# Gate logits multiplied inside the second normalisation, a scan-based routing on raw logits, and the whole token scatter inside the projections

## The chip, the cores and the metric

The kernel runs on one core of a Trainium2 chip. Its engines are TensorE (PE: matrix products and transposes; PEld: its weight loads), VectorE (DVE), ScalarE (ACT), GpSimd (POOL) and SyncE (SP, which here only issues transfers). SBUF is the on-chip memory, PSUM the accumulators of TensorE. The metric is the device time of one execution in microseconds (us).

## The reference, cut to what matters

Two layers over 4096 tokens of 256 features. Each normalises x, computes a branch s and a gate g, and returns x + s * silu(g). The first layer (a state space model with a linear gate) lies ahead of the change. In the second, s is an attention over 13 power-of-two offsets with a depthwise convolution of 7 taps and a linear attention beside it; g is a mixture of 32 experts, four per token, with a shared expert:

```python
scores = jax.nn.softmax(xf @ Wg, axis=-1)              # 4096 tokens x 32 experts
weights, indices = jax.lax.top_k(scores, TOP_K)
C = CAP_FACTOR * P // E                                # 2048 pairs per expert at most
for e in range(E):
    pos = jnp.nonzero(pair_expert == e, size=C, fill_value=P)[0]
    ...
    xg = xf[tok]
    out = swiglu(xg, W1[e], W2[e], W3[e]) * w[:, None]
    y = y.at[tok].add(out)
z = swiglu(xf, Ws1, Ws2, Ws3)
```

So for every (token, choice) pair the kernel needs its rank among the pairs of the same expert. The rank gives a slot in a table of 160 tiles of 128 slots (`SLOTS`); the token's row is written there, the experts run over the slots two tiles at a time (80 groups), and the results are gathered back.

## The kernel before, in words

The program is a sequence of stages; each is one block with an instruction stream per engine, and all engines meet at the border between two stages. Engines execute their streams in order; semaphores tie them together. `link` makes VectorE (or POOL) wait for its own last instruction. The stages that matter here:

`stage_mix0` ends the first layer and does the second normalisation. In its last loop (L958 to L966 on VectorE, L902 to L910 on ScalarE, L915 to L926 on TensorE) eight blocks of 512 tokens are scaled into `XN`, turned by TensorE in two halves (`f_tp`) and copied by VectorE and ScalarE into `XT`, which holds features on partitions and, per feature half, 32 tiles `j` of 128 tokens. SP stores the rows to `xn1` in DRAM.

`stage_projections_and_routing` has several parts at once.
- Logits: TensorE multiplies the gate weights with four tiles of `XT` at a time (L1120), ScalarE copies the 32 x 512 result to SBUF (L1220), TensorE turns it back tile by tile (L1126).
- First loop: for each of 32 tiles TensorE makes queries and values (L1147) and turns the values (L1136); ScalarE copies queries, values and turned values out (L1229, L1234, L1224); POOL copies the values into `V` (L1100).
- Routing, on VectorE beside the first loop: softmax (L1288 to L1297, the exponential on ScalarE after tile 4, L1239), the eight largest and their indices (L1299, L1302), one-hot tables per choice (L1308), a running count over the 32 tiles by doubling (L1316 to L1319), its totals `sa`; TensorE adds them over partitions when it is past tile 21 (`COUNT_AFTER`, L1153 to L1157); then tile starts per expert by doubling (L1332 to L1337), one-hot tables once more to pick each pair's slot (L1344 to L1347), the slot indices `SIDX` (semaphore `routed`), the weights `WK`, the gather indices `GIDX`, the expert of each tile `EXP` (semaphore `settled`).
- Second loop, which ScalarE opens with its wait for `settled` (L1252): per tile TensorE makes keys (L1192), the shared expert's hidden values (L1200), key-value sums (L1172) and the shared expert's output (L1183); VectorE computes key features, 56 convolution taps in eight blocks (L1377, L1380) and gates (L1386, L1389); ScalarE copies, exponentials, tanh, and the output rows z (L1250).
- Scatter: POOL issues one indirect transfer of 128 rows per tile and choice from four row buffers (L1106), for tiles 0 to 26 (`SENT_EARLY`). SP loads these rows (L1070) once a buffer's transfers have landed, and in the same stream stores z (L1072) and the convolution (L1076).

`stage_experts_and_attention` begins with POOL building the shift matrices `SH` (L1691 to L1695) and the mask `MASK` (L1697 to L1701), then sending the last 5 tiles (L1707). SP waits for all of it (`scattered`) before it loads slots and expert weights. The attention goes over 8 heads: TensorE shifts keys and values by partitions (L1614), VectorE multiplies and sums (L1756 to L1764), POOL adds the weighted values (L1723). A planner places the 80 groups of experts among the 26 steps of each head: it assumes 54 us per head and spreads the gates evenly from `START` = 52 to the last step.

`stage_mix1` gathers the experts' rows and finishes the output.

## Time and profile before

| what | us |
|---|---|
| median of 3 runs (lowest, highest) | 1507.49 (1504.95, 1509.7) |
| the profiled execution | 1501.68 |
| its span, first to last instruction | 1499.6 |
| logits to the last query and value tile | 490.8 to 577.4 |
| second loop, with what TensorE waits for ahead of it | 577.4 to 748.9 |
| experts and attention | 752.4 to 1313.2 |
| gathers and output | 1313.2 to 1499.6 |

All places below are microseconds from the start of the span of the profiled execution. VectorE is busy for 77% of the span, TensorE for 71%, POOL for 41%, ScalarE for 32%. The granted TensorE clock is given as a share of full speed; its mean is 0.868, and it is seen at two levels, 2.4 and 1.2 GHz (1.0 and 0.5). A row of the order of time gives start, duration, engine, line, operation, destination and sources, with shapes and the number of merged instructions, and in brackets the idle time ahead and what ended it.

### The profile page before, as it was taken

What the parts mean: (1) busy time and instruction counts of PE and PEld (TensorE: products, weight loads), DVE (VectorE), ACT (ScalarE), POOL (GpSimd) and SP (SyncE); (2) the same over time, 40 slices, a digit from 0 to 9 for tenths busy, and PEclk for the clock granted to TensorE, in tenths of its full rate; (3) what the DMA queues carried; (4) which work ended last, traced back from release to release, by engine and by line L of the source; (5) the groups of instructions that cost most, each with busy time, mean ns of one, the idle gap of its engine ahead of it and who ended that gap; (6) DMA issues with size and microseconds to landing.
All of it is one profiled execution on the core that took longest, in us unless ns stands there. A gap on an engine that the chain in (4) does not pass through costs nothing. (4 is left out here: it accounts for less than half of the span.)

```text
span 1499.6 us, 23737 instructions
## 1 busy us (share of the span) xinstructions
PE 1063.0 (71%) x7440; PEld 801.0 (53%) x7440; DVE 1153.3 (77%) x2080; ACT 480.4 (32%) x975; POOL 618.4 (41%) x480
## 2 busy tenths in 40 slices
PE   3605656455602995999757998989999998667776
PEld 3504545344402484888613666666666766455554
DVE  5587998873578199788768978788988879658776
ACT  2517667110044342233201323223323232233332
POOL 0010000004920035777565270707254361777775
PEclk9858787656856998999979999999999999979988
DMA  9105652899515001454323867677776867367675
GB/s 341 42 24 205 220 203 87 229 292 363 168 62 192 29 1 36 156 174 162 142 98 105 246 191 219 201 223 212 226 236 197 244 200 214 102 207 231 207 215 158
DMA packets 244965, 264.69 MB, mean 177 GB/s; under 512 B 22016, under 2 KB 229248, under 8 KB 242816
## 3 DMA queue, kind: packets, MB, share of 16 engines
q1 hardware_dynamic: 201568, 199.66, 42.8%
q0 software_dynamic: 12288, 33.57, 7.0%
q10 hardware_dynamic: 31008, 30.15, 6.1%
q8 instruction: 59, 0.97, 0.3%
q14 instruction: 42, 0.34, 0.1%
HBM read 166.57 MB, written 96.73 MB: 176 GB/s over the span
## 5 line engine op out<-in xcount | busy, mean ns | idle before, releaser
L1723 POOL TENSOR_TENSOR j_acc<-j_acc,j_pr 128x1024 f32<-128x1024 f32 x80 | 190.5, 2381 | 11.8 <-POOL j_acc L1723 0.4
L1589 PEld LDWEIGHTS j_hp<-j_xT,j_wa 128*128 128x128 f32 x1280 | 156.2, 193 | 9.5 <-issue 4.8
L1589 PE MATMUL j_hp<-j_xT,j_wa 128*128 128x128 f32 x1280 | 156.7, 276 | 0.9 <-ACT j_xT L1650 0.9
L1879 POOL DMA_INDIRECT m_gt<-slots_out,GIDX x128 | 135.7, 1060 | 41.4 <-issue 38.7
L1106 POOL DMA_INDIRECT slots_in<-g_xr,SIDX x108 | 125.1, 1158 | 38.3 <-issue 31.4
L1614 PE MATMUL j_slot<-K,j_sh 128*128 128x512 f32 x224 | 118.5, 646 | 22.0 <-DVE j_prod L1756 12.2
L1723 POOL TENSOR_TENSOR j_acc<-j_pr 128x1024 f32<-128x1024 f32 x8 | 18.8, 2353 | 278.0 <-DVEq L1795 278.0
L1764 DVE TENSOR_REDUCE j_sc<-j_prod 128x32 f32<-128x1024 f32 x104 | 127.7, 1228 | 3.6
L1614 PE MATMUL j_slot<-V,j_sh 128*128 128x512 f32 x224 | 114.2, 628 | 21.4 <-DVE j_pr L1787 17.2
L592 PE MATMUL c_vtp<-ident,c_v 128*128 128x128 f32 x256 | 44.7, 347 | 105.1 <-DVE c_v L519 105.1
L1663 ACT COPY j_ob<-j_op 128x512 f32<-128x512 f32 x80 | 46.9, 586 | 179.0 <-PE j_op L1601 179.0
L1756 DVE TENSOR_TENSOR j_prod<-Q,j_slot 128x512 f32<-128x512 f32 x112 | 72.7, 683 | 35.5 <-PE j_slot L1614 22.1
L1601 PE MATMUL j_op<-j_wb,j_gate 128*128 128x256 f32 x320 | 87.5, 397 | 14.9 <-DVE j_gate L1735 12.6
L592 PEld LDWEIGHTS c_vtp<-ident,c_v 128*128 128x128 f32 x256 | 39.1, 180 | 108.8 <-DVE c_v L519 108.8
L783 POOL TENSOR_TENSOR XN<-XN,e_d 128x512 f32<-128x512 f32 x16 | 20.3, 1269 | 183.3 <-PE e_ytp L737 183.3
L1976 DVE SCALAR_TENSOR_TENSOR m_z<-m_gt,WK,m_z 128x256 f32<-128x256 f32 x128 | 61.6, 481 | 37.4 <-DMA m_gt<-slots_out,GIDX 37.4
L1601 PEld LDWEIGHTS j_op<-j_wb,j_gate 128*128 128x128 f32 x320 | 58.8, 196 | 58.8 <-DVE j_gate L1735 34.1
L1787 DVE TENSOR_TENSOR j_pr<-j_slot,j_far 128x512 f32<-128x512 f32 x112 | 73.6, 687 | 20.0 <-PE j_slot L1614 13.1
L1200 PE MATMUL g_bank<-XT,WS 128*128 128x128 f32 x512 | 66.4, 284 | 19.5 <-DVE g_th L1389 19.5
L1650 ACT COPY j_xT<-j_tp 128x512 f32<-128x512 f32 x80 | 46.9, 586 | 97.4 <-PE j_tp L1575 90.4
L1200 PEld LDWEIGHTS g_bank<-XT,WS 128*128 128x128 f32 x512 | 62.0, 196 | 29.1 <-DVE g_th L1389 28.6
L1614 PEld LDWEIGHTS j_slot<-K,j_sh 128*128 128x128 f32 x224 | 41.1, 206 | 62.1 <-issue 29.6
(305 smaller groups left out, 2475.9 us busy)
## 6 DMA issues: line engine op xcount, KB each, us to landing
j_wa<-in_L_ffn_W_dram SPq DMA_DIRECT2D x320, 128.0 KB, 2.3
slots_in<-zero SPq DMA_DIRECT2D x20, 1024.0 KB, 6.7
j_xs<-slots_in SPq DMA_DIRECT2D x80, 256.0 KB, 3.4
j_wb<-in_L_ffn_W_dram SPq DMA_DIRECT2D x160, 128.0 KB, 2.7
slots_out<-j_ob ACTq DMA_DIRECT2D x80, 256.0 KB, 3.1
v_powers<-c_v SPq DMA_DIRECT2D x16, 1024.0 KB, 4.0
e_table<-padded_taps SPq DMA_DIRECT2D x32, 512.0 KB, 7.2
e_table<-v_powers SPq DMA_DIRECT2D x32, 512.0 KB, 6.8
```

Of the source, the lines that this page charges most:

```text
L592: last = pe.transpose(vtp[:, m // 4, m % 4, :], V[g % 2][:, m // GH, m % GH, :], ident[:])
L1106: pool.indirect_dma_start(xs_dram, bass.IndirectOffsetOnAxis(SIDX[:, j, n:n + 1], 0), xr[j % RING][:], None, bounds_check=SLOTS - 1, oob_i ...
L1200: last = pe.matmul(hp[b][:, s, m, :], w[:, d, m * P:(m + 1) * P], XT[:, d, j, :], start=(d == 0), stop=(d == KD - 1))
L1589: last = pe.matmul(hp[b][:, i, own], WA[b][:, t, i, d, :], xT[b][:, d, own], start=(d == 0), stop=(d == KD - 1))
L1601: last = pe.matmul(op[:, t, :], gate[b][:, t * P:(t + 1) * P], WB[r][:, t, :], start=True, stop=True)
L1614: pe.matmul(slot[n % NSLOT][:], SH[:, SHIFTS.index(1 << i), :], src[:, h, columns(hf), :], start=True, stop=True).then_inc(moved, 1)
L1723: pool.tensor_tensor(dst, first[:], PR[n % NPR][:], ALU.add).then_inc(folded, 1)
L1756: ve.tensor_tensor(prod[:, columns(hf), :], q[:, columns(hf), :], slot[n % NSLOT][:], ALU.mult).then_inc(taken, 1)
L1764: link(ve.tensor_reduce(SC[:, s, :], prod[:], AX_X, ALU.add))
L1787: ve.tensor_tensor(dst[:, columns(hf), :], slot[n % NSLOT][:], w[:, columns(hf), :], ALU.mult).then_inc(taken, 1)
L1879: pool.indirect_dma_start(gt[b][:, n, :], None, o_dram, bass.IndirectOffsetOnAxis(GIDX[:, j, n:n + 1], 0)).then_inc(got[b], 16)
L1976: return ve.scalar_tensor_tensor(z[:], gt[j % RING][:, n, :], WK[:, j, n:n + 1], z[:], ALU.mult, ALU.add)
```

## The change

Five things are done.

1. The logits move into the second normalisation. After each block's transposes TensorE multiplies the block before (16 columns of each of the 32 tiles of `XT`); VectorE copies the 32 x 512 result to `LT`; at the end 32 turns put the logits into two PSUM banks, `LG`, that live on into the next stage.
2. The routing takes the eight largest from the raw logits, and softmax follows later, on the differences to the largest. The four one-hot tables are built and kept in one operation, counts are kept expert by expert, and both running sums are one scan each (`FRESH` is zero at each expert's first tile and one elsewhere). `COUNT_AFTER` is 10 now, the exponential comes after tile 20.
3. The values are copied into `V` by ScalarE, not by POOL.
4. `SH` (now one 128 x 192 table) and `MASK` are built by POOL in this stage, and all 32 tiles are scattered in it. SP's stream only loads rows for the scatter; the stores of z and of the convolution are issued by ScalarE, z one iteration later than its copy.
5. The experts' stage has no scatter and no tables left, and `START` is 17.

```diff
+                def logits(i):
+                    pe.wait_ge(w_in, 16 * 5)
+                    for half in range(2):
+                        pe.wait_ge(xt_taken[half], i + 1)
+                    if i >= 2:
+                        pe.wait_ge(lgt_taken, i - 1)
+                    for d in range(D // P):
+                        last = pe.matmul(lgt[i % 2][:], WG[:, d, :], XT[:, d, :, block_columns(i)],
+                                         start=(d == 0), stop=(d == D // P - 1))
+                    last.then_inc(lgt_ready, 1)
...
+                    if i:
+                        logits(i - 1)
+                logits(NBK - 1)
+                pe.wait_ge(lgt_taken, NBK)
+                for j in range(NJ):
+                    last = pe.transpose(LG[j // (NJ // 2)][:, j % (NJ // 2) * NE:(j % (NJ // 2) + 1) * NE], LT[:, j, :],
+                                        ident[0:NE, 0:NE])
...
-    COUNT_AFTER = 21
+    COUNT_AFTER = 10
+    EXP_AFTER = 20
...
-                    if j + RING < SENT_EARLY:
-                        sp.wait_ge(sent[j % RING], 16 * TOPK * (j // RING + 1))
-                        sp.dma_start(xr[j % RING][:], token_rows(xn1_dram, j + RING)).then_inc(row_in[j % RING], 16)
-                    sp.wait_ge(zs_ready, j + 1)
-                    sp.dma_start(token_rows(z_dram, j), zs[j % 2][:]).then_inc(z_stored[j % 2], 16)
+                for j in range(RING, NJ):
+                    sp.wait_ge(sent[j % RING], 16 * TOPK * (j // RING))
+                    sp.dma_start(xr[j % RING][:], token_rows(xn1_dram, j)).then_inc(row_in[j % RING], 16)
...
+                def send_z(j):
+                    act.wait_ge(zs_ready, j + 1)
+                    act.dma_start(token_rows(z_dram, j), zs[j % 2][:]).then_inc(z_stored[j % 2], 16)
...
                     act.activation(th[b][:], hp[b][:, 0, :, :], ACT.Tanh, scale=0.5).then_inc(th_ready, 1)
+                    if j >= 3:
+                        send_z(j - 3)
                     if j >= 2:
                         store_z(j - 2)
+                    if j % PER_CONV == 1 and j > PER_CONV:
+                        send_conv(j // PER_CONV - 1)
...
+                tt(OH, over_choices(ie[:].unsqueeze(1).to_broadcast([P, NJ, NE])),
+                   IF[:, :, 0:TOPK].rearrange("p j n -> p n j").unsqueeze(3).to_broadcast([P, TOPK, NJ, NE]), ALU.is_equal)
+                a3 = by_expert(A).rearrange("p e j -> p j e")
+                tt(a3, OH[:, 0, :, :], OH[:, 1, :, :], ALU.add)
+                for n in range(2, TOPK):
+                    tt(a3, a3, OH[:, n, :, :], ALU.add)
+                link(ve.tensor_tensor_scan(B, FRESH, A, 0.0, ALU.mult, ALU.add))
...
-    START, END = 52.0, elapsed(STEPS * NH - 1)
+    START, END = 17.0, elapsed(STEPS * NH - 1)
...
-                for n, j in enumerate(range(SENT_EARLY, NJ)):
-                    if n >= RING:
-                        sp.wait_ge(sent[n % RING], 16 * TOPK * (n // RING))
-                    sp.dma_start(xr[n % RING], token_rows(xn1_dram, j)).then_inc(row_in[n % RING], 16)
-                sp.wait_ge(scattered, 1)
```

On TensorE, in the second normalisation and the start of the projections (`f_tp` are the transposes, `g_bank<-XT,WG` the logits, `g_bank<-ident,K` their turns), there stood before:

```order
L925 MATMUL f_tp<-ident,X 128x128 x64
L1120 MATMUL g_bank<-XT,WG 32x512 x4
L1126 MATMUL g_bank<-ident,K 128x32 x4
L1120 MATMUL g_bank<-XT,WG 32x512 x2
L1126 MATMUL g_bank<-ident,K 128x32 x4
```

and now:

```order
L943 MATMUL f_tp<-ident,X 128x128 x16
L929 MATMUL f_lgt<-XT,WG 32x512 x2
L943 MATMUL f_tp<-ident,X 128x128 x8
L929 MATMUL f_lgt<-XT,WG 32x512 x2
...
L943 MATMUL f_tp<-ident,X 128x128 x8
L929 MATMUL f_lgt<-XT,WG 32x512 x4
L951 MATMUL LG<-ident,f_lt 128x32 x32
```

The products of a block stand behind the transposes of the next one, and all turns behind the last products.

On VectorE, in the routing between the indices and `SIDX` (all tables are slices of `K`), the running count and what leads to it were before (`h_sa` are the totals):

```order
L1274 TENSOR_TENSOR K<-h_ie,K 128x1024
L1310 COPY K<-K 128x1024
L1274 TENSOR_TENSOR K<-h_ie,K 128x1024
L1274 TENSOR_TENSOR K<-K 128x1024
...
L1317 COPY K<-K 128x32
L1274 TENSOR_TENSOR K<-K 128x992
L1317 COPY K<-K 128x64
L1274 TENSOR_TENSOR K<-K 128x960
...
L1320 COPY h_sa<-K 128x32
```

and are now (`L1334` is the scan):

```order
L1302 TENSOR_TENSOR K<-h_ie,K 128x4096
L1302 TENSOR_TENSOR K<-K 128x32x32 x3
L1334 SCALAR_TENSOR_TENSOR K<-K 128x1024
L1335 COPY h_sa<-K 128x32
L1302 TENSOR_TENSOR K<-K 128x1024
```

Eighteen operations up to the totals became six; the softmax ones ahead of them stand behind `SIDX` now.

On TensorE, at the start of the experts' stage (`j_slot` are the shifts for the attention, `j_tp` and `j_hp` the transposes and hidden products of a group of experts), there stood before:

```order
L1614 MATMUL j_slot<-K,j_sh 128x512 x14
L1614 MATMUL j_slot<-V,j_sh 128x512 x9
L1575 MATMUL j_tp<-ident,j_xs 128x128 x4
L1614 MATMUL j_slot<-V,j_sh 128x512 x4
L1589 MATMUL j_hp<-j_xT,j_wa 128x128 x8
```

and now:

```order
L1622 MATMUL j_slot<-K,SH 128x512 x5
L1583 MATMUL j_tp<-ident,j_xs 128x128 x4
L1622 MATMUL j_slot<-K,SH 128x512 x2
L1583 MATMUL j_tp<-ident,j_xs 128x128 x4
L1597 MATMUL j_hp<-j_xT,j_wa 128x128 x8
```

The first group of experts stands behind five shifts where it stood behind 23.

## Rows read from the trace of the kernel before

**Rows 1.** Busy time by stretch: PE, PEld, DVE, ACT, POOL (count), clock, DMA.

```profile
511.60:577.40 65.80, 64.58 (x334) 56.03 (x333) 52.93 (x156) 32.17 (x99) 18.75 (x32) 1.00 0.00 1
577.40:593.30 15.90, 4.18 (x34) 3.89 (x32) 15.38 (x11) 0.00 (x0) 10.40 (x7) 0.76 0.14 49
```

**Rows 2.** List of waits: who for whom, us in total, times, longest.

```profile
ACT K L1256 <- DVEq L1361: 15.9, 1, 15.9
...
ACT g_zs L1250 <- DMA shared_out<-g_zs: 6.2, 3, 3.3
```

**Rows 3.** Order of time, TensorE: start, duration, what.

```profile
474.94 1.75 PE L925 MATMUL f_tp<-ident,X 128*128 128x128 f32 x8 [0.35 <-DVE XT L966]
...
486.47 1.34 PE L925 MATMUL f_tp<-ident,X 128*128 128x128 f32 x8 [0.51 <-DVE XT L966]
490.82 6.58 PE L1120 MATMUL g_bank<-XT,WG 128*32 128x512 f32 x8 [3.00 <-PEq L88]
...
499.52 0.43 PE L1126 MATMUL g_bank<-ident,K 32*128 32x32 f32 x4
499.88 1.90 PE L1120 MATMUL g_bank<-XT,WG 128*32 128x512 f32 x4
...
511.60 3.72 PE L1147 MATMUL g_bank<-WQKV,XT 128*128 128x256 f32 x16
...
572.30 1.89 PE L1147 MATMUL g_bank<-WQKV,XT 128*128 128x256 f32 x8
```

**Rows 4.** Order of time, VectorE, the routing and the second loop's first row.

```profile
526.01 3.07 DVE L1299 MAX8 K<-K 128x8 f32<-128x32 f32 x32
...
534.49 0.29 DVE L1304 CAST K<-h_i 128x256 f32<-128x256 uint32 x1
...
554.90 1.23 DVE L1274 TENSOR_TENSOR K<-K 128x1024 f32<-128x1024 f32 x1 [2.00 <-PE g_bank L1157]
...
579.84 0.23 DVE L1348 CAST SIDX<-h_pos 128x128 uint32<-128x128 f32 x1
...
581.39 5.49 DVE L1274 TENSOR_TENSOR K<-h_sb,h_ig 128x5120 f32<-128x5120 f32 x1
...
593.81 0.48 DVE L1405 TENSOR_SCALAR g_low<-K 128x256 f32<-128x256 f32 x1 [0.57 <-ACT K L1256]
```

**Rows 5.** Groups by line and shape: busy us, mean ns, idle before.

```profile
L966 DVE COPY XT<-f_tp 128x512 f32<-128x512 f32 x8 | 8.2, 1031 | 3.4 <-PE f_tp L925 3.4
```

**Rows 6.** Order of time, POOL: first two and last of 108 scatter transfers.

```profile
581.07 1.18 POOL L1106 DMA_INDIRECT slots_in<-g_xr,SIDX  x1 [5.73 <-DVEq L1349]
582.56 5.20 POOL L1106 DMA_INDIRECT slots_in<-g_xr,SIDX  x1 [0.30 <-issue]
...
737.28 1.51 POOL L1106 DMA_INDIRECT slots_in<-g_xr,SIDX  x1 [0.30 <-issue]
```

**Rows 7.** ScalarE in the second loop; landing of L1072; SP's next stage.

```profile
634.61 0.38 ACT L1250 ACTIVATE g_zs<-g_bank 128x256 f32<-128x256 f32 x1
635.13 0.37 ACT L1256 COPY K<-g_bank 128x256 f32<-128x256 f32 x1
...
DMA to landing us min/median/max: 1.7/2.0/3.7
...
752.43 1.77 SPq L1547 DMA_DIRECT2D j_ob<-xn  x4
```

**Rows 8.** Order of time, experts' stage: first shifts, VectorE's first, exponentials of heads.

```profile
756.43 4.43 PE L1614 MATMUL j_slot<-K,j_sh 128*128 128x512 f32 x6 [8.04 <-POOLq L1696]
...
761.63 1.28 DVE L1756 TENSOR_TENSOR j_prod<-Q,j_slot 128x512 f32<-128x512 f32 x2 [12.02 <-POOLq L1702]
...
797.69 0.50 ACT L1637 ACTIVATE j_sc<-j_sc 128x416 f32<-128x416 f32 x1 [34.16 <-DVE j_sc L1768]
...
861.48 0.50 ACT L1637 ACTIVATE j_sc<-j_sc 128x416 f32<-128x416 f32 x1
...
1278.24 0.50 ACT L1637 ACTIVATE j_sc<-j_sc 128x416 f32<-128x416 f32 x1
```

More of the change, by code:

```diff
@@ L44 @@
 FAR = 1.0e30
-SENT_EARLY = 27
 CLEARS = SLOTS // 1024
@@ L1217, in _ @@
                 act.preload_act_table(ACT.Exp)
-                for i in range(TURNS):
-                    act.wait_ge(lgt_ready, i + 1)
-                    act.copy(LT[:, JB * P * i:JB * P * (i + 1)], lgt[i % 2]).then_inc(lgt_taken, 1)
                 def keep_turned(j):
@@ L1342, in _ @@
-                tt(SL[:], SL[:], a[:], ALU.add)
-                tt(SL[:], SL[:], over_j(d[:]), ALU.add)
-                for n in range(TOPK):
-                    tt(OH[:], over_j(ie[:]), over_e(IF[:, :, n]), ALU.is_equal)
-                    tt(PR[:], OH[:], SL[:], ALU.mult)
-                    link(ve.tensor_reduce(POS[:, :, n], PR[:], AX_X, ALU.add))
+                link(ve.tensor_tensor_scan(ends[:], ones[:, 0:NE], ng[:], 0.0, ALU.mult, ALU.add))
+                tt(sa[:], ends[:], ng[:], ALU.subtract)
@@ L1348, in _ @@
+                tt(OH, OH, over_choices(SL), ALU.mult)
+                link(ve.tensor_reduce(POS[:].rearrange("p j n -> p n j"), OH, AX_X, ALU.add))
                 link(ve.tensor_copy(SIDX[:], POS[:]))
                 ve.sem_inc(routed, 1)
+                top = M8[:, :, 0:1]
+                for n in range(2):
+                    own = slice(n * NJ // 2, (n + 1) * NJ // 2)
+                    link(ve.tensor_tensor(E[:, own, :], lg[n], top[:, own, :].to_broadcast([P, NJ // 2, NE]), ALU.subtract))
@@ L1360, in _ @@
                 link(ve.tensor_copy(EXP[:], ex[:]))
+                ve.wait_ge(exped, 2)
+                link(ve.tensor_reduce(total[:], E, AX_X, ALU.add))
+                link(ve.reciprocal(total[:], total[:]))
+                tt(WK[:], W4, KEPT[:], ALU.mult)
+                tt(WK[:], WK[:], total[:].unsqueeze(2).to_broadcast([P, NJ, TOPK]), ALU.mult)
                 ve.sem_inc(settled, 1)
@@ L2072, in gated_s4d_then_ripple_moe @@
                 WS = [late.sb(f"WS{n}", [P, D // P, HS]) for n in (1, 3, 2)]
+                LG = [logits.ps(f"LG{n}", [P, 2 * D]) for n in range(2)]
                 stage_mix0(nc, X, w_qkv, w_gate, ws1, ws2, ws3, ident, X, G0, XN, XT, WQKV, WG,
-                           WS, x1_dram, xn1_dram)
+                           WS, LG, x1_dram, xn1_dram)
         k.recycle()
```

232 lines of the change are left out of this document (94 added, 138 removed).

## The prediction

> **What bounds the kernel now.** I read the busy time by stretch first, then the list of waits, then the order of time of each engine around the places that the diff touches. The change lies in one part of the program: the second normalisation, the projections with the routing, and the start of the experts. The last part, up to the end at 1499.6, is a chain of gathers on POOL that the change leaves as it is, so it moves with whatever comes before it.
>
> In the projections TensorE is the bound: its query and value products follow each other every 1.95 us from 511.60 to 574.19 [rows 3]. It cannot begin before the logits, which have TensorE to themselves from 490.82 [rows 3]. Beside the products VectorE computes the routing, and is late: `settled` comes at about 593, 19 us after the last product, and from 577.4 to 593.3 TensorE works 4.18 us [rows 1, 4]. ScalarE, which opens the second loop, waits 15.9 us for it [rows 2]. The reader sees VectorE's first row of that loop at 593.81 [rows 4]. Beside this loop POOL scatters, from 581.07 to 738.79, one transfer per 1.46 us (107 steps in 156.2 us) [rows 6]. The next stage opens at 752.43 [rows 7], and VectorE begins there only at 761.63, after POOL has built two constant tables and TensorE, idle so far, has run three moves in 4.43 us [rows 8].
>
> **The change part by part.** I follow a clock through the profiled execution (1501.68 us with 1499.6 of span; the median of the runs, 1507.49, is 5.8 above it) and apply the difference to the median.
>
> *Logits beside the normalisation.* TensorE's own work stays: eight pairs of products and 32 turns. What goes is the idling at the copies between them. New order: two blocks of transposes to 476.69 (474.94 + 1.75), six more at 1.34 (8.0), eight pairs at 1.90 (15.2): 499.9. The copies of VectorE and ScalarE between them (1.03 us for a block, about as much for the logits) lie beside the pair of products of the block before, as each block now holds TensorE 3.2 us. Then a last copy, 0.9, and 32 turns at 0.36 per four (2.9): 503.7. A border of 2 us (TensorE idled 3.00 at it, 1.0 of that beside ScalarE's last copy; now TensorE itself is last): 505.7. Before, TensorE came out of its 3.0 us of idling at the lower of its two levels, and the first eight rows took 6.58 us where two times 1.90 was due later [rows 3]: I charge the products 2.8 us for that. So they run as if from 508.5 instead of 511.60: 3.1 us gained. Bounds: TensorE stays at the high level (5.9), or it reads the tokens slowly, which are now 32 pieces of 16 elements where before they were 512 in a row; no row shows that reading. On the writing side VectorE needs 1.03 us for 512 elements scattered one by one [rows 5], and 1.23 for 1024 in a row [rows 4], so at worst I double the pair: 15.2 us more, a loss of 12. I take no loss, the pieces being 16 long.
>
> *Routing.* It starts at the border, 505.7. MAX and MAX_INDEX took 8.2 us for 32 tokens each (526.01 to 534.2), the cast 0.3. One comparison of 4096 elements: 4.4 (the 5120-element one took 5.49). Three additions of 1024 with scattered columns: between 1.23 and 2.06, I take 1.7, 5.1. The scan of 1024 has no row: from 1.23, an addition, to twice that; 1.8. With a copy the totals are ready at 525.7. TensorE reaches their product after the eleventh tile, 508.5 + 11 x 1.95 = 530.0, so VectorE waits there as it does now (2.00 us [rows 4]) and 4 us of error are covered. After it: nine small ones of 0.2, two of 1.25, one of 1.7, two of 4.4, a cast: 15 us. `routed` falls at 545.5, 34.3 us earlier than 579.84 + 0.23. Subtraction, kept flags, GIDX, the tile table (5.49 twice) and the weights add 16.5: `settled` at 562, ahead of the last product at 508.5 + 62.6 = 571.1. So the exponential, the softmax division and `settled` cost nothing, under the products; if VectorE were 9 us slower that cover would be gone. ScalarE takes the values twice in the products (about 0.4 more per tile); it has been busy 32.17 us of 65.8 there [rows 1], so nothing.
>
> *Second loop.* Its first VectorE row can come 3.6 us after the last product (two copies of 0.8 and the first key copy between): 574.7 instead of 593.81, 19.1 us gained. The loop with its border lasts 752.43 - 593.81 = 158.6. From this I take 4.1 for ScalarE's three waits for the stores of z (6.2 in total [rows 2], of which part is covered): they came when SP, which issues z and the scatter's loads in order, stood waiting for the scatter. I add 2.4 for ScalarE's own issues now: the key copy starts 0.52 us after the z copy [rows 7], of which 0.28 is that copy itself, so an issue of 0.35 to 0.4 delays it by some 0.1, in three of four iterations. End of stage by the loop: 731.6. By the scatter: 545.5 + 1.0 + 127 x 1.46 + 3.1 to land and release = 735.0; it will run a little faster while VectorE rests before 574, by perhaps 1.5. I take 734: 18.4 us gained.
>
> The Trainium skill, "DMA: Bandwidth & Descriptors", section "Issuing engines are not separate DMA queues", says that issuing from several engines saves only the sequencer's time, as all transfers run on the same 16 engines. By that rule the 4.1 us would stay; the loop would end at 735.7 and the sum be 1.7 us worse. Here the z stores themselves landed in 2.0 us median, 3.7 at most [rows 7], while ScalarE waited up to 3.3 us for them [rows 2], so the row speaks for a wait in SP's order.
>
> The Trainium skill, "SBUF — State Buffer", section "Who interferes with whom", lets a copy stall GpSimd's descriptors, a two-input tensor_tensor not. This case's trace differs: the second indirect transfer took 5.20 us beside the 5.49 us tensor_tensor that begins at 581.39 [rows 4, 6], and that pair meets again in the changed kernel. By the rule the scatter would end 4 us earlier, and the sum be 2.4 better, the loop then being last.
>
> *Start of the experts' stage.* The tables SH and MASK move into POOL's idle time in the projections (some 20 operations that are over long before `routed`). VectorE then waits only for two moves at the low level, 1.48 us each, instead of 9.2: it begins effectively 2.6 us after the border. Gained: 6.6. Bounds 4.8 and 8.5. The SP part of the scatter (2 us of loads, 20 transfers, `scattered`) is gone too.
>
> *Experts spread over more heads.* Exponentials mark the heads: 63.8 us with 7 gates, then six of 69.5 on average with 11.5 gates; the first half head without gates took 36.1 [rows 8]. Now 3 gates fall into that half and 10 to 11 into each interval: 38.6 + 7 x 68.1 = 515.3 against 516.6. Gained 1.3, from -14.3 (any head with experts takes 69.5, the half 44.7) to 6.
>
> Sum: 18.4 + 6.6 + 1.3 = 26.3, the 3.1 of the logits being inside the 18.4. 1501.68 - 26.3 = 1475.4; from the median, **1481**.
>
> **Rivals.** (1) *z stores late on ScalarE's stream: slower.* Each z row is now sent one iteration later and must have landed when the next copy into its buffer comes, about 4.9 us after the issue (an iteration of 4.6 plus the two steps between). What lands later holds ScalarE, and with it the key copy and VectorE, in each of 32 iterations. Against it: 3.7 us at most on SP's queue [rows 7]. For it: three waits already. At 5.7 us the 26 us are eaten, and it decides from there; at 6.6, 54 us are lost: 1535. (2) *TensorE reads the 16-element pieces at half speed:* 15.2 more, all after it late by as much: 1496. For it, the slow scattered copies [rows 5]; against it, that those move single elements. (3) *Experts cost by presence, not by number:* 15.6 less gained, 1497. For it: the intervals of 66 to 72 us don't follow their 11 or 12 gates; against it the 63.8. (4) *The change doesn't reach the end,* because the scatter, of 128 transfers and not 108, slows the loop as much as it starts earlier: 1507. Against it: POOL would have to need 1.6 us and more per transfer.
>
> **How the numbers follow.** Within 0.3%, 4.5 us, a measurement of this kernel can't be told from no change. Forecast (1468 to 1490): 0.62. Rival 2: 0.11. Rival 3: 0.11. Better than 1468 (high level throughout, no send cost, a wider gain from spreading): 0.06. Rival 4: 0.04. Rival 1: 0.06. So faster 0.90, same 0.04, slower 0.06. The range goes from 1466 to 1497: it holds the forecast, rivals 2 and 3, and leaves out some 0.15.
>
> **What would show it.** In the changed profile: products beginning near 506, no wait of ScalarE for `settled`, the first scatter near 546 and the last near 732, VectorE's loop beginning near 575 and no ScalarE wait for z, the next stage at 734 with VectorE in it by 737. Logits pairs of 3 us and more show rival 2; ScalarE waits for shared_out, rival 1; exponentials still 69.5 apart, rival 3. The forecast is wrong if `routed` comes after 555, since the scatter then ends the stage that much later.

## The result, and the profile after

The changed kernel takes 1480.96 us (median of four runs, 1479.6 to 1481.83), the kernel before 1506.22: a ratio of 0.9828, with an interval from 0.9808 to 0.9848. In a second comparison it was 1476.01 against 1507.38, ratio 0.9781 (0.9746 to 0.9815). The profiled execution took 1481.0 us, its span 1479.3.

TensorE, the second normalisation and the first loop, in order of time (start, duration, engine, line, what; L943 are the transposes, L929 the logits, L951 their turns, L1158 queries and values):

```profile
475.84 1.97 PE L943 MATMUL f_tp<-ident,X 128*128 128x128 f32 x8 [53.89 <-DVE X L992]
...
487.76 1.09 PE L943 MATMUL f_tp<-ident,X 128*128 128x128 f32 x8
488.78 1.90 PE L929 MATMUL f_lgt<-XT,WG 128*32 128x512 f32 x4
490.62 1.09 PE L943 MATMUL f_tp<-ident,X 128*128 128x128 f32 x8
...
501.75 2.17 PE L951 MATMUL LG<-ident,f_lt 32*128 32x32 f32 x32 [0.77 <-DVE f_lt L973]
505.61 6.40 PE L1158 MATMUL g_bank<-WQKV,XT 128*128 128x256 f32 x16 [1.69 <-PEq L87]
...
512.07 1.89 PE L1158 MATMUL g_bank<-WQKV,XT 128*128 128x256 f32 x8
```

These answer [rows 3]: transposes and logits follow each other without idle time, a block every 2.86 us, and a pair of logit products takes 1.90, as it did when it read 512 tokens in a row.

VectorE, the routing and the first row of the second loop, against [rows 4] (L1319 finds the eight largest, L1334 is the scan):

```profile
505.61 1.67 DVE L1319 MAX8 K<-LG 128x8 f32<-128x32 f32 x16 [3.92 <-PEq L87]
...
514.91 4.43 DVE L1302 TENSOR_TENSOR K<-h_ie,K 128x4096 f32<-128x4096 f32 x1
519.37 6.28 DVE L1302 TENSOR_TENSOR K<-K 128x1024 f32<-128x1024 f32 x3
525.69 2.29 DVE L1334 TENSOR_TENSOR_SCAN K<-K 128x1024 f32<-128x1024 f32 x1
...
530.24 0.19 DVE L1305 TENSOR_SCALAR h_ng<-g_bank 128x32 f32<-128x32 f32 x1 [0.67 <-PE g_bank L1168]
...
545.59 0.23 DVE L1358 CAST SIDX<-K 128x128 uint32<-128x128 f32 x1
...
548.80 5.49 DVE L1302 TENSOR_TENSOR K<-h_ends,g_th 128x5120 f32<-128x5120 f32 x1
...
562.60 0.29 DVE L1302 TENSOR_TENSOR WK<-WK,h_total 128x128 f32<-128x128 f32 x1
574.46 0.29 DVE L1428 TENSOR_SCALAR g_low<-K 128x256 f32<-128x256 f32 x1 [11.56 <-ACT K L1273]
```

`SIDX` is cast 34 us earlier than before, and VectorE, which used to be late for the second loop, now waits 11.56 us for it. The busy time by stretch says the same (columns as in [rows 1]): TensorE is busy for 65.49 of 65.50 us of the first loop, and between the two loops there are 3.4 us where there were 15.9.

```profile
505.60:571.10 65.50, 65.49 (x322) 56.39 (x322) 54.67 (x132) 39.39 (x127) 25.80 (x41) 0.96 0.13 44
571.10:574.50 3.40, 2.18 (x15) 1.89 (x15) 0.04 (x1) 3.21 (x8) 2.60 (x3) 1.00 0.37 124
```

The end of the stage and the start of the experts, in order of time by engine: POOL's first, third, fourth and last of 128 transfers (against [rows 6]), ScalarE's last store of the convolution, SP's first issue of the next stage ([rows 7]), VectorE's first product and three exponentials ([rows 8]):

```profile
546.87 1.16 POOL L1133 DMA_INDIRECT slots_in<-g_xr,SIDX  x1 [32.59 <-issue]
...
549.68 5.47 POOL L1133 DMA_INDIRECT slots_in<-g_xr,SIDX  x1 [0.30 <-issue]
555.45 0.97 POOL L1133 DMA_INDIRECT slots_in<-g_xr,SIDX  x1 [0.30 <-issue]
...
727.59 0.97 POOL L1133 DMA_INDIRECT slots_in<-g_xr,SIDX  x1 [0.31 <-issue]
...
725.20 0.47 ACTq L1267 DMA_DIRECT2D convolved<-g_ca  x1
...
732.52 0.89 SPq L1539 DMA_DIRECT2D j_xs<-slots_in  x2
...
734.64 0.69 DVE L1738 TENSOR_TENSOR j_prod<-Q,j_slot 128x512 f32<-128x512 f32 x1 [9.05 <-PE j_slot L1622]
...
775.00 0.50 ACT L1644 ACTIVATE j_sc<-j_sc 128x416 f32<-128x416 f32 x1
848.35 0.50 ACT L1644 ACTIVATE j_sc<-j_sc 128x416 f32<-128x416 f32 x1
...
1255.10 0.50 ACT L1644 ACTIVATE j_sc<-j_sc 128x416 f32<-128x416 f32 x1
```

The border lies at 732.5 where it lay at 752.4, 4.0 us behind the end of the last transfer. The forecast's own stretches, with two profiles of each kernel (the second ones are the experiments before_again and after_again, below), in us; a border is SP's first issue in the new stage:

| stretch | before | forecast | changed |
|---|---|---|---|
| first transposes of the second normalisation to first product (L1147, now L1158) | 39.0, 37.7 | 33.1 | 29.8, 29.3 |
| first product to the experts' border | 240.8, 241.2 | 228.3 | 226.9, 226.6 |
| border to first exponential | 45.3, 45.3 | 41.2 | 42.5, 43.9 |
| seven intervals between exponentials | 480.5, 485.1 | 476.7 | 480.1, 477.1 |
| last exponential to first gather | 37.6, 37.6 | 37.6 | 36.3, 36.4 |
| 127 steps of gathers | 172.9, 175.8 | 172.9 | 177.0, 177.2 |
| sum | 1016.1, 1022.6 | 989.8 | 992.6, 990.5 |

### The profile page after: what moved, and what is told of

Same layout as the page of the kernel before. It is cut to its first block and busy times, and to the rows that moved or that the text cites. A ratio compares the mean times of both kernels' runs of the same rounds, so it can differ in the third digit from the quotient of the medians.

```text
span 1479.3 us, 23680 instructions
## 1 busy us (share of the span) xinstructions
PE 1066.2 (72%) x7440; PEld 806.7 (55%) x7440; DVE 1150.4 (78%) x2054; ACT 489.9 (33%) x1002; POOL 596.8 (40%) x444
## 5 line engine op out<-in xcount | busy, mean ns | idle before, releaser
L1133 POOL DMA_INDIRECT slots_in<-g_xr,SIDX x128 | 143.0, 1117 | 71.3 <-issue 69.8
L1597 PEld LDWEIGHTS j_hp<-j_xT,j_wa 128*128 128x128 f32 x1280 | 159.9, 197 | 10.0 <-issue 5.3
L1597 PE MATMUL j_hp<-j_xT,j_wa 128*128 128x128 f32 x1280 | 160.6, 280 | 1.0 <-ACT j_xT L1657 1.0
L1861 POOL DMA_INDIRECT m_gt<-slots_out,GIDX x128 | 139.7, 1092 | 39.7 <-issue 38.7
L1622 PE MATMUL j_slot<-V,SH 128*128 128x512 f32 x224 | 116.7, 643 | 22.8 <-DVE j_pr L1769 21.5
L1622 PE MATMUL j_slot<-K,SH 128*128 128x512 f32 x224 | 111.2, 614 | 16.2 <-PEq L1089 8.2
L1609 PE MATMUL j_op<-j_wb,j_gate 128*128 128x256 f32 x320 | 91.9, 412 | 28.1 <-DVE j_gate L1718 26.5
L1211 PE MATMUL LG<-XT,WS 128*128 128x128 f32 x512 | 65.3, 281 | 15.3 <-DVE g_th L1412 15.3
L1622 PEld LDWEIGHTS j_slot<-V,SH 128*128 128x128 f32 x224 | 40.6, 200 | 62.3 <-DVE j_pr L1769 37.7
L1211 PEld LDWEIGHTS LG<-XT,WS 128*128 128x128 f32 x512 | 61.0, 193 | 24.7 <-DVE g_th L1412 24.1
```

The costliest lines, as they stand in the source:

```text
L1133: pool.indirect_dma_start(xs_dram, bass.IndirectOffsetOnAxis(SIDX[:, j, n:n + 1], 0), xr[j % RING][:], None, bounds_check=SLOTS - 1, oob_i ...
L1211: last = pe.matmul(hp[b][:, s, m, :], w[:, d, m * P:(m + 1) * P], XT[:, d, j, :], start=(d == 0), stop=(d == KD - 1))
L1597: last = pe.matmul(hp[b][:, i, own], WA[b][:, t, i, d, :], xT[b][:, d, own], start=(d == 0), stop=(d == KD - 1))
L1609: last = pe.matmul(op[:, t, :], gate[b][:, t * P:(t + 1) * P], WB[r][:, t, :], start=True, stop=True)
L1622: pe.matmul(slot[n % NSLOT][:], SH[:, SHIFTS[0] - (1 << i):SHIFTS[0] - (1 << i) + P], src[:, h, columns(hf), :], start=True, stop=True).th ...
L1861: pool.indirect_dma_start(gt[b][:, n, :], None, o_dram, bass.IndirectOffsetOnAxis(GIDX[:, j, n:n + 1], 0)).then_inc(got[b], 16)
```

## The experiments

All but the two repeats are the changed kernel with one edit; numbers of stretches are to be read against the last column above. Each was profiled once. The three runs with another START, split, split_early and after_again have four to ten executions each, the others only the profiled one.

**before_again**: the kernel before, without an edit.

> The kernel before, unchanged, for a second profile of it. The two profiles at hand differ at places that the change does not touch: the second normalisation's transposes begin at 472.62 before and 475.84 after (+3.2), and 127 steps of the last gathers take 172.9 and 177.0 us (+4.1). Theory: both are the spread of one execution to the next, so this profile shows the transposes anywhere from 471 to 477 and the gathers from 172 to 178, and the profiled execution of before (1501.68 against a median of 1506 to 1507) was one of the quicker ones: time 1505 to 1509. Rival: the change itself costs 7 us at these places; then this profile repeats 472.6 within 0.5 and 172.9 within 1.

It took 1513.15 us, above the 1505 to 1509 expected, beside 1510.9 for another run of the same kernel in that comparison. TensorE's first transposes and SP's first issue of the experts' stage:

```profile
476.60 1.97 PE L925 MATMUL f_tp<-ident,X 128*128 128x128 f32 x8 [53.93 <-DVE X L961]
...
755.46 1.77 SPq L1547 DMA_DIRECT2D j_ob<-xn  x4
```

The transposes begin 4.0 later than in the first profile (472.62), so the later start of the changed kernel is no cost of the change: over all profiles, of either kernel, that place lies between 471.7 and 477.6. Its experts' intervals are 4.6 longer than in the first profile, its gathers 2.9. The stretch from the first product to the border repeats within 0.4. The profile that the forecast was worked out on was a quick execution, which is why the sum of -26.3 was put on the median and not taken as a time of its own. The gathers stay 175.2 to 177.2 in all profiles of the changed kernel and its variants; whether 1 to 3 us of that belong to the change isn't settled.

**routed_late**

```diff
+                link(ve.tensor_reduce(ex[:], G1[:], AX_X, ALU.add))
                 link(ve.tensor_copy(SIDX[:], POS[:]))
```

> The changed kernel with one more sum over 5120 elements (5.49 us on VectorE, its result overwritten later) ahead of the cast to SIDX, so that routed comes 5.5 us later (near 551.3) and the second loop of VectorE still begins near 574.5, as 11.6 us of waiting cover it. Theory: the scatter ends the projections stage, so the last transfer moves from 728.6 to 734 and the next stage from 732.5 to 738.0, the total 5.5 later. Rival: the second loop with its last stores ends it, the scatter having slack; then the next stage moves by 2 or less.

`SIDX` was cast 5.6 us later after the first product, and the border came 233.8 us after it, 6.9 to 7.2 later, in 1491.67 us: the scatter ends the stage, and a late `routed` is paid in full (the other 1.3 is the scatter itself, 183.0 us long instead of 181.7). VectorE's cast, ScalarE's first exponential of the routing (L1246), POOL's last transfer and SP's first issue of the next stage; the first product lay at 506.79:

```profile
552.38 0.23 DVE L1359 CAST SIDX<-K 128x128 uint32<-128x128 f32 x1
...
554.59 1.06 ACT L1246 ACTIVATE K<-K 128x1024 f32<-128x1024 f32 x1 [2.63 <-DVEq L1367]
...
735.70 0.97 POOL L1133 DMA_INDIRECT slots_in<-g_xr,SIDX  x1 [0.30 <-issue]
...
740.62 0.89 SPq L1540 DMA_DIRECT2D j_xs<-slots_in  x2
```

The expectation missed one thing. ScalarE, which in the changed kernel reaches the exponential 2.9 us after VectorE has the differences ready, now stands 2.63 us for them, and with it the copies that TensorE needs: VectorE's second loop began 71.1 us after the first product instead of 68.9. `EXP_AFTER` = 20 leaves 3 us, not the 11.6 of the wait ahead of the loop.

**settled_late**

```diff
                 link(ve.tensor_reduce(ex[:], G1[:], AX_X, ALU.add))
+                link(ve.tensor_reduce(ex[:], G1[:], AX_X, ALU.add))
+                link(ve.tensor_reduce(ex[:], G1[:], AX_X, ALU.add))
+                link(ve.tensor_reduce(ex[:], G1[:], AX_X, ALU.add))
+                link(ve.tensor_reduce(ex[:], G1[:], AX_X, ALU.add))
```

> The changed kernel with four more sums over 5120 elements (22.0 us on VectorE) behind the one that gives the experts of the tiles, so that settled comes at 585 instead of 563. Theory: the 11.6 us of VectorE's wait before its second loop cover half, the loop begins 10.4 later (585) and ends at 736 instead of 725.6; with 3 us to land its last stores the next stage opens at 739, 6.3 later, the scatter (ending 728.6) no longer being last. Rival: no cover, settled was still what released the loop: loop 22 later, stage near 750. Third: the loop has far more slack than 4 us, and the stage moves by 1 or less.

The loop began 79.6 us after the first product (501.14) instead of 68.9, 10.7 later for 22.0 of work: the cover is 11.3. The border moved by 6.4, from 226.9 to 233.3, and the stage was now ended by the loop's last stores. VectorE's last routing row and the loop's first, ScalarE's last store, SP's first issue; and of the same time, one of the added sums and a transfer of POOL beside it:

```profile
579.86 0.29 DVE L1302 TENSOR_TENSOR WK<-WK,h_total 128x128 f32<-128x128 f32 x1
580.72 0.29 DVE L1432 TENSOR_SCALAR g_low<-K 128x256 f32<-128x256 f32 x1 [0.57 <-ACT K L1273]
...
731.18 0.44 ACTq L1267 DMA_DIRECT2D convolved<-g_ca  x1
...
734.40 0.89 SPq L1543 DMA_DIRECT2D j_xs<-slots_in  x2
...
555.25 5.49 DVE L1376 TENSOR_REDUCE g_low<-K 128x160 f32<-128x5120 f32 x1
...
555.97 0.98 POOL L1133 DMA_INDIRECT slots_in<-g_xr,SIDX  x1 [0.30 <-issue]
```

From the end of the last issue (731.62) to the border are 2.8 us. With that the changed kernel's loop would have let go of the stage at 725.67 + 2.8 = 728.5; the scatter let go at 732.5. These are the 4 us of slack that the expectation worked with. The landings in the traces (when a transfer reports that its data are written) say the same: here the last store landed at 733.91, 0.5 ahead of the border, and in the changed kernel it landed 4.5 ahead of the border (728.03) and the last transfer 2.5 (730.00). The time, 1479.17 us, is no longer than the changed kernel's, since this execution began its second normalisation 4.2 us earlier and had short intervals; the stretch, not the time, decides here.

**sp_sends**

```diff
-                for j in range(RING, NJ):
-                    sp.wait_ge(sent[j % RING], 16 * TOPK * (j // RING))
-                    sp.dma_start(xr[j % RING][:], token_rows(xn1_dram, j)).then_inc(row_in[j % RING], 16)
+                for j in range(NJ):
+                    if j + RING < NJ:
+                        sp.wait_ge(sent[j % RING], 16 * TOPK * (j // RING + 1))
+                        sp.dma_start(xr[j % RING][:], token_rows(xn1_dram, j + RING)).then_inc(row_in[j % RING], 16)
+                    sp.wait_ge(zs_ready, j + 1)
+                    sp.dma_start(token_rows(z_dram, j), zs[j % 2][:]).then_inc(z_stored[j % 2], 16)
...
-                    if j >= 3:
-                        send_z(j - 3)
```

> The changed kernel with the stores of z and of the convolution back in SP's stream between the loads for the scatter, as before the change. The prediction put 4.1 us on SP's order (ScalarE waiting for late z stores) against 2.4 us for ScalarE's own issues. Theory: ScalarE again waits for z stores, in several places of 1 to 3 us, the loop ends 3 to 5 us later (729 to 731 instead of 725.6), and the next stage opens 1 to 3 us later than 732.5, as the scatter hides most of it. Rival (the stores compete for the same transfer engines whoever issues them): z waits stay away and the loop ends within 1 us of 725.6. Third: the loads for the scatter, standing behind stores in SP's stream, hold the scatter back, which then ends after 731.

1489.97 us, and a border 239.9 us after the first product: 13.0 later. First come two rows from the list of waits (who for whom, us in total, times, longest), then SP's fifth load, its first store of z and its sixth load, POOL's first transfer of the sixth tile, and the border:

```profile
POOL slots_in L1143 <- DMA g_xr<-xn: 15.1, 5, 13.9
ACT g_zs L1268 <- DMA shared_out<-g_zs: 12.1, 8, 3.3
```

```profile
559.43 0.33 SPq L1099 DMA_DIRECT2D g_xr<-xn  x1
588.93 0.35 SPq L1101 DMA_DIRECT2D shared_out<-g_zs  x1
589.32 0.43 SPq L1099 DMA_DIRECT2D g_xr<-xn  x1
...
592.31 1.13 POOL L1143 DMA_INDIRECT slots_in<-g_xr,SIDX  x1 [13.88 <-DMA g_xr<-xn]
...
747.13 0.91 SPq L1538 DMA_DIRECT2D j_xs<-slots_in  x2
```

The first and the third theory hold together. ScalarE waits for z again, eight times, and the second loop takes 153.8 us on VectorE instead of 151.0 (to the end of the last store's issue it takes 156.7 instead of 151.2). But the larger part is the third: the scatter now starts 28 us before the loop, the sixth load stands in SP's stream behind the first store of z, which the loop delivers only at 588.9, and POOL waits 13.88 us for it. The scatter took 194.7 us instead of 181.7. From the first product to the border this leaves 239.9 us, against 240.8 and 241.2 in the kernel before, which sends 20 transfers fewer in that stage: without the move of the stores the earlier `routed` hardly shortens the stage.

**start52, start35, start80**: `START, END = 17.0, ...` with 52, 35 and 80 in place of 17.

> The changed kernel with START back at 52, so that the first half head (first product to first exponential) has no experts and the next interval 7 gates, as before the change. In the changed profile the half took 40.4 us (36.1 before), the seven intervals together 480.1 (480.6 before): spreading lost 3.9 where the prediction had it gain 1.3. Theory (an interval costs about the same with 10, 11 or 12 groups, so thinning pays nothing, and filling the empty first half costs): half 36, first interval 64 to 65, the others 69 to 70; the experts' stage 3 to 5 us shorter, the total 0.997 of the changed kernel. Rival (each group costs, and thinning pays): half 36, but the other intervals rise to 70 or more, total 1 to 3 us longer than the changed kernel.

> The changed kernel with START at 35, between 17 and 52. Over the profiles so far the seven intervals between exponentials add up to 474.7 to 481.8 with 17 and 480.6 to 486.8 with 52 (the kernel before included), and the way from the border to the first exponential is 42.5 with 17 and 39.3 with 52: net, 17 is ahead by some 2 us. Theory (each group costs a little, and the filled half head costs 3): 35 lies between, border to first exponential 39 to 42 and intervals 478 to 485, the total within 4 us of after_again. Rival (an optimum in the middle): 4 us or more shorter than after_again.

> The changed kernel with START at 80: the first 1.5 heads without experts, 12 to 14 groups in each later interval. Theory (cost by presence, TensorE not yet full): another 2 to 4 us shorter than with 52, as a whole interval without experts takes about 54 to 58 and the six others 70. Rival (TensorE, busy for 63 of 70 us with 12 groups, becomes the bound at 13 and 14): the intervals rise to 73 to 75 and the total is 5 to 15 us longer than with 52.

| START | border to first exponential | seven intervals | both |
|---|---|---|---|
| 17, two profiles | 42.5, 43.9 | 480.1, 477.1 | 522.6, 521.0 |
| 35 | 39.0 | 482.1 | 521.1 |
| 52 | 39.3 | 486.8 | 526.1 |
| 80 | 39.3 | 511.0 | 550.3 |

With 52 the kernel took 1485.8 us (1479.24 to 1493.52), ratio to before 0.9884 (0.9833 to 0.9936), above the changed kernel's 0.9828 and 0.9781, where the theory had it at 0.997 of the changed kernel. So the theory that spreading had lost 3.9 us, which rested on one profile of each kernel, isn't borne out; the rival fits better, with 70.5 us on average for the six intervals behind the first. With 17 the two columns together lie between 517.3 and 524.3 in eight profiles (the changed kernel and the other experiments, but tables_late). Against the one profile of 52 that is a gain of 2 to 9, where the forecast had 1.3; as the intervals of the kernel before, also with 52, differ by 4.6 between two profiles, and its intervals were up to 6.3 shorter than these, that there is any gain isn't settled. With 35 the time is 1478.04 against 1476.01 for the changed kernel beside it, no difference. With 80 it is 1508.39 us, all of the change's gain gone and 22.6 longer than with 52, where the rival had 5 to 15. Of its seven intervals the first, which by the planner has one group, takes 62.6 us, where seven groups took 63.8; the six others take 71.5 to 79.9, 74.7 on average, as the rival had it.

By the planner's counts, 10 and 11 groups to an interval can't be told apart (66.0 to 73.4 us with 17), 12 take 69.6 to 74.1 with 52 and 80, and 13 take 75.4 and 79.9. In the six crowded intervals with 80 TensorE is busy for 65.5 to 69.5 us each, which fits the rival's bound; no run tests whether it is the cause.

**tables_late**: `SH` and `MASK` are built by POOL at the start of the experts' stage, and TensorE and VectorE wait for them.

> The changed kernel with SH and MASK built by POOL at the start of the experts' stage again (in the new, shorter form: one table of 128 x 192, then 13 rows of MASK), and VectorE waiting for both before its first product. The prediction put 6.6 us on taking this wait away. Theory: VectorE's first product comes 7 to 9 us after the border instead of 2.1, and the stage is 5 to 6 us longer. Rival: the experts' first loads and transposes, which begin at the border too, hide it, and the stage is no more than 2 us longer.

SP's first issue of the stage and VectorE's first product:

```profile
729.57 0.89 SPq L1529 DMA_DIRECT2D j_xs<-slots_in  x2
...
735.62 1.29 DVE L1740 TENSOR_TENSOR j_prod<-Q,j_slot 128x512 f32<-128x512 f32 x2 [12.99 <-POOLq L1697]
```

VectorE begins 6.0 us after the border instead of 2.1, 1 us short of the 7 to 9 expected; one affine select on POOL has taken the place of seven. From the border to the first exponential are 45.4 us instead of 42.5 and 43.9: of the 3.9 by which VectorE begins later, 1.6 to 3.0 remain. That lies between theory and rival, nearer to the rival. The time is 1479.68 us. With 52 or 35, where no group of experts is due in that half head, the same way takes 39.0 to 39.3, 6.0 to 6.3 less than before the change, when VectorE began 9.2 us after the border: there nearly the whole of the wait comes back.

**logits_apart**

```diff
-                    if i:
-                        logits(i - 1)
-                logits(NBK - 1)
+                for i in range(NBK):
+                    logits(i)
```

> The changed kernel with the eight pairs of logit products behind all transposes instead of between them (the copies to LT too). This measures what the interleaving is worth and whether the products read the 16-element pieces at full speed. Theory: transposes wait again for copies (some 15 us for eight blocks), then 8 x 1.90 and the turns: from the first transposes to the border 33 to 35 us instead of 29.8, everything behind 3 to 5 us later. Rival: the copies between transposes are not what TensorE waits for, and the stretch stays within 1 us of 29.8.

From the first transposes to the first product 33.4 us instead of 29.8 and 29.3; the theory holds, and the interleaving itself is worth 3.6 to 4.1. TensorE waits 0.66 to 0.73 us at six blocks for a copy, the time is 1481.18 us, and the 32 products take 13.92, 1.74 a pair, on pieces of 16 elements:

```profile
486.29 1.17 PE L943 MATMUL f_tp<-ident,X 128*128 128x128 f32 x8 [0.66 <-DVE XT L996]
487.40 13.92 PE L929 MATMUL f_lgt<-XT,WG 128*32 128x512 f32 x32
```

**split**

```diff
-                tt(G1[:], ends[:].unsqueeze(1).to_broadcast([P, NTL, NE]), ig[:].unsqueeze(2).to_broadcast([P, NTL, NE]),
-                   ALU.is_le)
+                for n in range(10):
+                    own = slice(n * NTL // 10, (n + 1) * NTL // 10)
+                    tt(G1[:, own, :], ends[:].unsqueeze(1).to_broadcast([P, NTL // 10, NE]),
+                       ig[:, own].unsqueeze(2).to_broadcast([P, NTL // 10, NE]), ALU.is_le)
```

> The changed kernel with the comparison of 5120 elements behind routed (5.49 us, two operands in SBUF) split into ten of 512. In the changed profile the scatter's third transfer takes 5.47 us beside it, where its neighbours take 0.97. Theory: a transfer waits while such an operation runs and goes on between two of them; with ten short ones the third transfer takes 1 to 2 us, the scatter ends some 4 us earlier, and the stage, then ended by the loop's last stores (2.8 us after the last issue, as in settled_late), opens the next one 222.5 to 224 us after the first product instead of 226.9; the total about 3 us shorter. Rival 1: the transfers are held for the sum of the ten operations all the same (several of them at 1.5 us): nothing gained. Rival 2: the stage is ended by the loop at the same time anyway: less than 1 us gained.

VectorE's ten comparisons, and POOL's third, fourth and eighth transfer:

```profile
548.00 7.22 DVE L1302 TENSOR_TENSOR K<-h_ends,g_th 128x512 f32<-128x512 f32 x10
...
548.87 1.39 POOL L1133 DMA_INDIRECT slots_in<-g_xr,SIDX  x1 [0.30 <-issue]
550.57 1.14 POOL L1133 DMA_INDIRECT slots_in<-g_xr,SIDX  x1 [0.30 <-issue]
...
556.37 0.97 POOL L1133 DMA_INDIRECT slots_in<-g_xr,SIDX  x1 [0.30 <-issue]
```

The third transfer takes 1.39 instead of 5.47, and the four behind it 1.14 to 1.15 instead of 0.97: a transfer waits for an operation that is running and then goes on. The scatter is 179.1 us long instead of 181.7, so 2.6 of the expected 4 are gained there. The border lies at 225.1 instead of 226.6 to 226.9, 1.6 to 1.9 earlier and 1 short of the expectation. By the landings the scatter still ends the stage: its last transfer took 3.0 us to land instead of 2.4, and the border follows 2.5 behind that, as there. The last store landed 1.5 ahead of the border, not 0.5 as in settled_late; that two stores of z held ScalarE for 3.3 us near the end of this run didn't set the border. The time is 1474.03 us, ratio 0.9764 (0.9733 to 0.9795), too near to the changed kernel's 1476.01 beside it to tell the two apart by it.

**after_again**: the changed kernel, without an edit.

> The changed kernel, unchanged, beside the other two on this chip, for a second profile and a second comparison with before. The kernel before showed two profiles 11 us apart. Theory: the parts that the change touches repeat (first transposes to first product 29.8, first product to the next stage's border 226.9, each within 0.7), while the start of the second normalisation (471 to 478), the sum of the experts' intervals (515 to 522 from the half head on) and the gathers (175 to 177.5) wander; time 1474 to 1490, ratio to before 0.981 to 0.988. Rival: the parts touched wander as much, and the agreement of the forecast with the median is accident in these too.

1476.01 us, ratio 0.9781, below the 0.981 to 0.988 expected, while the time lies inside its range. The stretches are in the table of the first section: 29.3 and 226.6, as expected, and the intervals and gathers lie inside their ranges too.

**split_early**: split, and

```diff
-    COUNT_AFTER = 10
+    COUNT_AFTER = 9
...
-                tt(a3, OH[:, 0, :, :], OH[:, 1, :, :], ALU.add)
-                for n in range(2, TOPK):
-                    tt(a3, a3, OH[:, n, :, :], ALU.add)
+                part = K[:, 5, :, :]
+                tt(part, OH[:, 0, :, :], OH[:, 1, :, :], ALU.add)
+                tt(part, part, OH[:, 2, :, :], ALU.add)
+                tt(a3, part, OH[:, 3, :, :], ALU.add)
```

> The run before with the comparison in ten pieces, and in addition the first two of the three additions of one-hot tables go to a table in token order (they took 2.09 us each with scattered columns; in order an addition of 1024 takes 1.23) and TensorE adds the totals after tile 9 instead of 10. Theory (the scatter ends the stage and begins when routed falls): routed 1.7 to 2.0 us earlier after the first product (38.1 to 38.5 instead of 40.2), the scatter as long as with the ten pieces (179), the next stage's border 223 to 224 us after the first product (225.1 with the pieces, 226.6 to 226.9 in the changed kernel), the total 2 to 4 us below the changed kernel. Rival: the loop's last stores hold the border near 225 now; then routed moves and the border doesn't.

VectorE's three additions and the cast, ScalarE's last store, SP's first issue (first product at 502.82):

```profile
516.56 4.48 DVE L1302 TENSOR_TENSOR K<-K 128x1024 f32<-128x1024 f32 x3
...
540.48 0.23 DVE L1359 CAST SIDX<-K 128x128 uint32<-128x128 f32 x1
...
722.01 0.44 ACTq L1267 DMA_DIRECT2D convolved<-g_ca  x1
...
725.24 0.89 SPq L1542 DMA_DIRECT2D j_xs<-slots_in  x2
```

`SIDX` is cast 37.7 us after the first product instead of 40.0, and the border comes at 222.4 instead of 226.6 to 226.9, earlier than the 223 to 224 expected. It now lies 2.8 us behind ScalarE's last store, as in settled_late, and 5.0 behind the last transfer: the loop ends the stage. By the landings the scatter let go only 0.9 us ahead of it, and an earlier `routed` alone should bring nothing more, which no run tests. The time is 1471.02 us (six runs, 1467.42 to 1477.35), ratio to before 0.9771 (0.9729 to 0.9812), the lowest median of all kernels here. The border is 4.2 to 4.5 us earlier than in the changed kernel by the profiles; by the ratios alone, 0.9771 against 0.9828 and 0.9781, the two aren't told apart.

## Why the prediction was right, and where its steps were off

The time, 1481, was met, and the sum of the stretches too (-26.3, against -27.8 between the means of two profiles each, and -25.3 and -31.4 between the medians of the two comparisons). Some of that is luck: single executions of these kernels lie 10 us apart, and errors cancel, as the first two stretches came out 3.3 to 3.8 and 1.4 to 1.7 us shorter than forecast, the next two and the gathers 1.3 to 2.7, 0.4 to 3.4 and 4.1 to 4.3 longer. By its steps:

- *Logits beside the normalisation.* Right in kind, with a gain 3.3 to 3.8 us too small: the transposes of a block take 1.09 where TensorE doesn't pause (charged 1.34), the turns 2.17 (2.9). The pair at 1.90 was right, and rival 2, half speed on 16-element pieces, is refuted by the rows. The border is followed by slow products as before: 6.40 us for the first sixteen, at a granted clock of 0.57 (0.54 over the first logits before), so that the rest runs as if from 512.07 - 2 x 1.95 = 508.2. That this lies near the forecast's 508.5 is luck, as the second normalisation began 3.2 later in this execution; counted from the first transposes it is 32.3 us where the forecast had 35.9.
- *Routing.* The three additions took 2.09 us each, not 1.7, the scan 2.29, not 1.8. The totals came 2.5 late, and the wait for TensorE took it up (0.67 left of it). `SIDX` ended at 545.8, forecast 545.5 (the operations that it lists after 530.0 add up to 545.0); from the first product that is 40.2 against 39.8. The Trainium skill, "DVE: opcode table, instruction layouts, handler registers and perf-mode slots", section "6. Datapath and trigger behaviour", has this scan at half throughput; the rows agree roughly, 2.29 against 1.23 for an addition of the same 1024.
- *Cover.* `settled` does lie under the products: settled_late shows 11.3 us of cover, used up before anything moved; the 9 worked out went only to the last product, and VectorE's 11.56 us of waiting go on to the first key copy. That the exponential "costs nothing" held only by 2.9 us, which the forecast did not see; routed_late shows ScalarE standing when it is exceeded. ScalarE's second copy of the values did cost nothing: it is busy 39.39 us in the first loop instead of 32.17, and TensorE 65.49 of 65.50.
- *Which end comes last.* Scatter 735.0, loop 731.6, in that order: confirmed by routed_late (paid in full) and settled_late (4 us of slack), at 732.5 and 728.5. The step per transfer was 1.42, not 1.46.
- *The stores of z.* Here the step failed, though the sum did not show it. It priced their move at 4.1 gained and 2.4 lost on ScalarE, 1.7 in all, and the scatter at 1.46 per transfer with nothing holding it. sp_sends has 2.8 for the loop by VectorE's last row and 5.5 by the last store, so the 1.7 was too small. What the step left out is what else stood in SP's stream: the loads for the scatter. With the scatter ahead of the loop they would have waited for the loop's stores, and the move is worth 13.0 us, most of the stage's gain of 14. It is worth that only together with the earlier `routed`, which the scatter follows in full (routed_late, tested for 5.6 us); the earlier `routed` without it leaves 239.9 of 240.8 us. The rule weighed there, from the Trainium skill, "DMA: Bandwidth & Descriptors", section "Issuing engines are not separate DMA queues", has only the sequencer's time saved by a second issuing engine. On the transfers themselves the trace agrees: z landed in 2.0 us median on SP's queue ([rows 7]) and in 1.8 on ScalarE's. But an issuing sequencer's time includes its waits: in sp_sends SP stood from 559.8 to 588.9 for the first z, which held POOL for 13.88 us.
- *Start of the experts' stage.* 6.6 was the price of the tables. It comes back as 6.0 to 6.3 only where the first half head has no experts; with three groups in it tables_late, whose shorter tables hold VectorE for 3.9, finds 1.6 to 3.0. This term and the next were added as if independent, and that run speaks against it. Border to first exponential took 42.5 and 43.9, forecast 41.2: the three groups cost 3.2 to 4.9 there, charged 2.5.
- *Experts spread.* Forecast 1.3 gained; the one profile with START = 52 has 2 to 9, the kernel before intervals up to 6.3 shorter, so the size stays open. The intervals are 68.6 and 68.2 on average (forecast 68.1). Rival 3, cost by presence, would put border to first exponential and intervals at some 533 us together, by the forecast's own terms; they take 517.3 to 524.3.
- *Not in the sum:* the border ahead of the gathers. SP's first issue of the last stage came 1.94 us after POOL's last addition before the change and 0.29 after it, and the first gather 2.7 us behind that addition before and 1.0 after, in every profile. No run tests why.
- *Rivals 1 and 4.* ScalarE waited for no store of z in either profile of the changed kernel; they landed in 2.2 us at most, so the 5.7 from which rival 1 decides is far. POOL needed 1.42 us per transfer, below the 1.6 of rival 4.

## What to carry to other kernels

When a step moves earlier, look at every instruction that shares a queue with what feeds it: an in-order issuer that carries both the loads of an early stream and the stores of a late one ties the two together, and the profile of before shows little of it as long as both run at the same time. Where two streams end a stage almost together, delay each of them by a known amount in turn: the two shifts give the order and the slack between them, and say when to stop improving one. Judge a change of a per cent by the stretch it touches, in two profiles of each kernel: here the stretch from the first product to the border repeats within 0.4 us and the one ahead of it within 1.3, while whole executions differ by 10.

## What the runs showed of the hardware

- An indirect transfer issued by POOL waits while VectorE compares two SBUF operands (5.47 us beside a comparison of 5.49, 1.39 at most beside ten of a tenth), and not beside sums of 5.49 us with one operand (0.98). In "SBUF — State Buffer", section "Who interferes with whom", the Trainium skill infers that a two-input tensor_tensor does not stall descriptor generation; split speaks against that for these transfers. The same section has a VectorE instruction with two SBUF inputs contend with a GpSimd instruction that reads SBUF, which agrees with the rows, as these transfers take their indices from `SIDX` there; whether that read is what waits no run tests.
- TensorE reads 32 pieces of 16 elements as fast as 512 in a row: 1.90 and 1.74 us a pair against 1.90.
- Three additions with scattered columns take 2.09 us each where a row in order takes 1.23; writing two of the three in order brought them from 6.28 to 4.48 together.
